# Two attention layers of a graph network: order of register loads and row sums on VectorE

### What is the reference?

```python
def gat_conv(x, src, dst, W, a_src, a_dst, bias):
    h = (x @ W).reshape(n, H, C)                     # H=4, C=256
    al_s = jnp.einsum('nhc,hc->nh', h, a_src)
    al_d = jnp.einsum('nhc,hc->nh', h, a_dst)
    e = jax.nn.leaky_relu(al_s[src] + al_d[dst], 0.2)
    emax = jax.ops.segment_max(e, dst, num_segments=n)
    w = jnp.exp(e - emax[dst])
    denom = jax.ops.segment_sum(w, dst, num_segments=n)
    out = jax.ops.segment_sum(h[src] * (w / denom[dst])[:, :, None], dst, num_segments=n)
    return out.reshape(n, H * C) + bias

h = relu(gat_conv(xn, src, dst, W1, a_src1, a_dst1, b1))
h = relu(gat_conv(h, src, dst, W2, a_src2, a_dst2, b2))
gnn = h @ Wfc + bfc
```

### Which lines change?

In VectorE's program of both layers the base offset of item i+2 is now loaded at the start of the step, ahead of the low part. The base of item i+1 is not loaded again in the pair's first step: it is carried over the loop in a register. The row sums of layer 2 are added behind the combination instead of ahead of the exponents.

```diff
         start = c.n - before
+
+        carried = e.alloc_register(f"carried_base{layer}")
+        e.reg_mov(carried, base[1])
         n = pairs(e)
         with e.Fori(0, n) as tt:
             it = e.snap(tt)
             c.base, c.n = e.snap(it * start + (start + before)), 0
             for p in range(2):
                 i = e.snap(it * 2 + p)
+                base = [base[1] if p else e.snap(carried, min_val=0, max_val=3 * ROW), base_of(e, i + 2)]
                 first_low(i, p)
                 prepare(i + 2, it + 1, p)
-                base = [base[1] if p else base_of(e, i + 1), base_of(e, i + 2)]
+                softmax_exponents(i + 2, it + 1, p, base[1])
+                combine(i + 1, 1 - p, base[0])
                 if not first:
                     summed(i, it, 1 - p)
-                softmax_exponents(i + 2, it + 1, p, base[1])
-                combine(i + 1, 1 - p, base[0])
                 softmax_weights(i + 2, p, base[1])
                 if first:
                     t = tile_of(e, i)
                     e.wait_ge(h_out[p], it * 16 + 16)
                     e.tensor_copy(ho[:, p, DEN:ROW], K["den0"][:, bass.ds(t, 1)].to_broadcast([P, HEADS])).then_inc(S["den_ready"], 1)
+            e.reg_mov(carried, base[1])
             assert c.n == start, (c.n, start)
```

### What does the profiler show before the change?

One profiled execution on the slowest core, in us unless ns is written; L12 is line 12 of the kernel. 1 busy time (PEld: TensorE's weight loads), 2 busy tenths in 40 slices (PEclk: granted clock), 3 DMA queues, 4 the chain that ended last, 5 costly groups with the idle time before them and its releaser, 6 DMA issues. The chain is left out here.

```text
span 3969.1 us, 78768 instructions
## 1 busy us (share of the span) xinstructions
PE 3713.6 (94%) x20988; PEld 3122.7 (79%) x20988; DVE 2515.6 (63%) x7743; ACT 2012.3 (51%) x5055; POOL 965.9 (24%) x1354
## 2 busy tenths in 40 slices
PE   3699999999969999999999889999996899999997
PEld 1598989999869999999999866666664677777775
DVE  9777766666545555555555477777774566666665
ACT  0466666666634444444444456666663344443442
POOL 0333331000012222222222233333332222222221
PEclk9899999999979999999999999999998999999998
DMA  1244433333322222222222234444443333332320
GB/s 65 85 165 135 139 131 137 134 134 137 124 76 84 87 87 84 86 87 88 84 86 85 88 112 131 132 132 133 132 133 102 107 106 95 95 106 85 105 85 35
DMA packets 236782, 419.87 MB, mean 106 GB/s; under 512 B 34618, under 2 KB 116666, under 8 KB 236746
## 3 DMA queue, kind: packets, MB, share of 16 engines
q1 hardware_dynamic: 188986, 291.82, 23.4%
q10 hardware_dynamic: 25936, 86.13, 5.5%
q0 software_dynamic: 21824, 41.50, 3.6%
HBM read 254.25 MB, written 188.37 MB: 112 GB/s over the span
## 5 line engine op out<-in xcount | busy, mean ns | idle before, releaser
L1316 PE MATMUL ps_h<-w_high,features_t_parts 128*128 128x346 f32 (+2 forms) x5120 | 1500.1, 351 | 0.0
L1316 PEld LDWEIGHTS ps_h<-w_high,features_t_parts 128*128 128x128 f32 x5120 | 920.7, 189 | 99.2 <-issue 53.0
L1316 PE MATMUL ps_h<-w_low,features_t_parts 128*128 128x346 f32 (+2 forms) x2560 | 869.0, 339 | 0.0
L1093 ACT ACTIVATE features_t<-ps_t,bias_c 128x128 f32<-128x128 f32 x1296 | 369.5, 368 | 280.8 <-PE ps_t L1310 271.3
L1316 PEld LDWEIGHTS ps_h<-w_low,features_t_parts 128*128 128x128 f32 x2560 | 484.9, 189 | 10.6
L782 PE MATMUL ps_h<-w,x_norm_t 128*128 128x346 f32 x2844 | 466.4, 321 | 1.6 <-DVE x_norm_t L672 1.6
L782 PEld LDWEIGHTS ps_h<-w,x_norm_t 128*128 128x128 f32 x2844 | 458.0, 189 | 8.4 <-issue 1.9
L1035 POOL TENSOR_TENSOR features_t_parts<-features_t,features_t_parts 128x512 fp32r<-128x512 f32 x160 | 203.9, 1274 | 1040.9 <-ACT features_t_parts L1100 1040.9
L1079 ACT ACTIVATE weights_steep<-ps_b,exponent_shifts 128x64 f32<-128x64 f32 x656 | 214.7, 327 | 437.9 <-DVE exponents L1203 437.9
L1190 DVE TENSOR_REDUCE edge_max<-ps_b 128x4 f32<-128x256 f32 x164 | 68.9, 420 | 399.9 <-PE ps_b L1286 399.9
L1228 DVE SCALAR_TENSOR_TENSOR state<-state,base_scale,ps_a 128x256 f32<-128x256 f32 x648 | 267.0, 473 | 2.7 <-PE ps_a L1302 2.7
(11 more groups left out here) (350 smaller groups left out, 6205.0 us busy)
## 6 DMA issues: line engine op xcount, KB each, us to landing
state<-h_table SPq DMA_DIRECT2D x166, 520.0 KB, 3.5
h_table<-next_rows SPq DMA_DIRECT2D x80, 520.0 KB, 2.7
h_table<-h_rows ACTq DMA_DIRECT2D x79, 520.0 KB, 2.7
g_xn_t<-x_norm_t_parts SPq DMA_DIRECT2D x80, 512.0 KB, 6.1
x_norm_t_parts<-x_norm_t ACTq DMA_DIRECT2D x79, 512.0 KB, 3.5
x_sum_rows<-x_sums SPq DMA_DIRECT2D x82, 256.0 KB
gnn_out<-next_rows SPq DMA_DIRECT2D x80, 256.0 KB, 2.0
x_sums<-stage SPq DMA_DIRECT2D x79, 256.0 KB, 3.0
```

The source lines that it names most:

```text
L1093: last = e.activation(ff[:, j, b * P:(b + 1) * P], pst[:, b * P:(b + 1) * P], ACT.Relu, bias=bcol[:, 4 * j + b:4 * j + b + 1])
L1316: last = e.matmul(out, ft[:, p, a, k * P:(k + 1) * P], (wh, wl)[b][:, k, c0:c1], start=(k == 0 and n == 0), stop=(k == KH - 1 and n == 2))
```

### How fast was the old version?

| | before |
|---|---|
| time, median of 3 | 3972.09 us |
| time of the profiled execution | 3970.79 us |
| its span | 3969.1 us |
| TensorE matmul busy | 3713.6 us (94%) |
| VectorE busy | 2515.6 us (63%) |
| ScalarE busy | 2012.3 us (51%) |
| GpSimd busy | 965.9 us (24%) |
| granted clock, mean | 0.978 |
| result rows stored in layer 2 (`gnn_out`) | 80 stores, one for each item: 40 pairs |

### Did it help?

The kernel now needs 2.6% more time.

The changed kernel takes 4077.31 us (median of 4 runs, 4074.0 to 4079.56) beside 3972.51 us (median of 4, 3971.67 to 3972.94) for the kernel before: 104.8 us or 2.6% slower, ratio 1.0263 with a 95% interval of 1.0249 to 1.0277. I had forecast 3948 us.

The account below looks back on a forecast made before the run. TensorE was taken to bound layer 1 fully and layer 2 except for idle time before transposes; 40 pairs x 0.65 us = 26 us, perhaps 2 us less for a leftover stall: 3972 - 24 = 3948 us, range 3937 to 3960 us.

Parts of the forecast that it names:

- Where the kernel is bound: Layer 1: TensorE sets the time, busy 50.00 of 50.00 us, so the change gains 0 us there.
- The idle time of layer 2: Layer 2: TensorE idles 0.65 us per pair before a combined row's first transposes; 40 pairs give 26 us.
- The row sums moved behind the combination: Layer 2, VectorE: the 0.69 us sum goes behind other work; with the loads' change the combination could start 1.1 us earlier.
- The sum's cost on VectorE: Layer 2: the moved sum delays the softmax weights by about 0.3 us, where VectorE had waited that long for ScalarE.
- The load ahead of the low part: Layer 2, VectorE: it may push low part, diagonal and spread logits by a few tenths of a us in both halves.
- The way to a slower end: Layer 2: load and register work cost 0.8 us or more per item, TensorE 0.3 us per pair: 3984 us; slower 0.03.

### Why was the prediction wrong?

The main cause of the measured outcome, 4077.3 us in place of 3972.5: moving layer 2's row sums behind the combination holds back a DMA that another engine issues. With that move alone the kernel took 4076.1 us; with the changed kernel's loop on VectorE and only SyncE's order altered, so that it issues the next row's load before it waits for the sums, 3966.6 us. SyncE runs its program in order: wait for the sums, store, sums load, and only then the load that the combination had already permitted. The load is issued 3.5 us after the combination in place of 0.9 us (0.6 us of it waiting for the sum, 2.9 us SyncE's own issues), VectorE waits 1.8 us for it in every item, and the loop from sum to sum takes 10.25 us per item where TensorE needs 8.6.

Point by point:

- **Where the kernel is bound.** I said that TensorE sets layer 1 and the change moves nothing there. For layer 1 this is right: its rows span 1104.1 us in both kernels.
- **The idle time of layer 2.** I put it at 0.65 us per pair, 26 us in 40 pairs, all released by one register load of about 0.8 us too many ahead of the combination. Right, and sized well: with the base carried in a register and nothing else changed the kernel took 3945.5 us, 27.5 us less, and TensorE had no idle time in the window.
- **The row sums moved behind the combination: the step that failed.** I counted the sum as an instruction of VectorE alone, 0.69 us that could go anywhere behind the combination for a cost of 0.3 us. I read neither who waits for its semaphore nor what stands behind that wait. SyncE waits for it in each step, ahead of the load. SyncE's timeline would have said it: in the kernel before, the store and the sums load were issued at 2706.18 and 2707.40 us, and the state load at 2709.97 us, 5.7 us ahead of its use at 2715.70 us. With 4.4 us for issue and landing, as measured in the same half of a pair in the changed kernel, that left 1.3 us to spare, and the move delays the issue by 2.6 us (3.5 - 0.9) while it brings the use forward.
- **The sum's cost on VectorE.** I put it at 0.3 us of delay for the softmax weights. With the late DMA taken away (SyncE's order altered) the changed kernel took 3966.6 us, and with the sums put back ahead of the exponents, and SyncE's order as it was, 3956.2 us. Of these 10.4 us, TensorE's waits for the low part between 2320 and 2980 us, 5.9 us longer with the sum behind the combination, explain the larger part; where the rest is lost, and what SyncE's order has to do with it, stays open. In the stretch read, the sum fills the 0.3 us in which VectorE waited for ScalarE, and the weights start 0.51 us after the combination's end in place of 0.34 us, a delay as I had said and somewhat smaller. But the move had nothing to gain, since with one register load less and the sums in their old place TensorE no longer waited for the combination.
- **The load ahead of the low part.** I said a few tenths in both halves, and counted 2 us in all. It cost 10.7 us (3956.2 us with that load ahead of the low part, 3945.5 us with it behind the diagonal of edge logits, both with the base carried in a register and the sums in their old place). The profile lays VectorE's 0.80 us of idle time before the low part to ScalarE, but ScalarE's high part had ended at 2711.86 + 0.63 = 2712.49 us and the low part began at 2713.18 us, 0.69 us later; in the kernel before it began 0.04 us later (2711.11 + 0.63 = 2711.74, 2711.78). So the engine was at its register work, a reading that the 10.7 us bear out. Behind the diagonal a load also shows, as 0.47 us of "issue" per item (18.7 / 40), but there its price is off TensorE's path.
- **The way to a slower end.** I named the load ahead of the low part and the loop's register work, with 0.3 us of TensorE's time in each pair, and 3984 us. As the cause of a slower end this was wrong: both register changes together, with the sums in their old place, gained 16.8 us. The wait itself was there, for the low part and not for the spread logits as I had it: 0.38 us in each pair.

Two places of the Trainium skill bear on this. The page "DMA: Bandwidth & Descriptors", section "Anatomy of one DMA — SWDGE (gpsimd) path", says that DMA engines don't wait on semaphores, and that any such wait happens on the issuing sequencer before dispatch; this case agrees: SyncE issued the load 3.5 us after the combination that permitted it, behind a wait that wasn't the load's own. Its section "Latency and other measured facts" gives about 600 ns as the floor of a `tensor_load`, a load into a register; here the "issue" time ahead of the sums was 1.21 us with two such loads and 0.42 us with one, so a load cost about 0.8 us, above that floor.

### What carries over to other kernels?

Before an instruction is moved, follow its semaphore: find who waits for it, and what that engine's program holds behind the wait. An engine that issues DMAs for several purposes issues them in program order, as SyncE does here, so a store's wait can hold a load that feeds the bottleneck; put the load that closes the loop ahead of waits that can come late. And try the parts of a change apart: here the carried register was worth 27.5 us by itself, the load ahead of the low part took 10.7 us of it back, and the moved sums cost 121 us more (4077.3 against 3956.2 us).

### What did the runs show that I had not expected?

- A register load that only moves to another place of the same step costs 10.7 us in 80 items of layer 2, though it needs no data of that step: what matters is which instruction the engine comes late to. The trace names the engine that released last, not the register work, and 0.69 us of a 0.80 us wait was not that engine's.
- Moving one 0.69 us instruction by a few places lengthened the items by 1.27 us each on average (10.25 - 8.98), although the changed kernel also had one register load less per pair: the wait of 1.8 us that it caused, by way of another engine's order, is longer than the instruction itself.
